# Score products for the row maxima in pairs of half-height tiles, and a final sum over 128 partitions

### What does this kernel compute?

```python
def attention(x, z, Wq, Wkv, Wo):          # x 32x100x128, z 32x1444x64
    Q = (x @ Wq.T).reshape(B, 100, 16, 8)
    KV = (z @ Wkv.T).reshape(B, 1444, 2, 16, 8)
    attn = softmax(einsum('bqhd,bkhd->bhqk', Q, KV[:, :, 0]) * 8 ** -0.5)
    return einsum('bhqk,bkhd->bqhd', attn, KV[:, :, 1]).reshape(B, 100, 128) @ Wo.T

x = x + tanh(g_xattn) * attention(layernorm(x), ctx_512, Wq, Wkv, Wo)
# experts: logits from wqkv; the best two of eight, weighted by their softmax
# expert e: (silu(a) * g) @ w2[e].T   with  a, g = split(x @ w1[e].T)
x = x + tanh(g_ffn) * experts(layernorm(x))
```

### What was edited?

Heads are laid out anew in the products for the maxima: the eight even heads first, whose channels lie in partitions 0 to 63, then the eight odd ones, in partitions 64 to 127. A row group that lies within one half then needs only 64 partitions of the contraction. Six pairs of row groups (t, t+7) are multiplied as two products of 64 rows each, into two banks of the ring; group 6 stays whole. There are still 39 products and 39 maxima, now in 21 uses of the ring instead of 39. In the main loop they stand at positions "a" and "c", at most one use at each. Ahead of the loop, the keys and the values of a later entry are put between the maxima of the first. The last stage holds tokens as 25 rows in each of 128 partitions instead of 32 in 100: x goes to DRAM by pieces during the attention and comes back in the new layout during the expert tiles, and the results are loaded in four parts on two DMA queues instead of eight chunks on one.

```diff
-SM = RT * NC
+WHOLE = (ROWS // 2) // 128
+PAIRS = [(t, t + WHOLE + 1) for t in range(WHOLE)]
+USERS = [(tiles, c) for tiles in PAIRS[:3] + [(WHOLE,)] + PAIRS[3:] for c in range(len(CH))]
+SM = len(USERS)
+PARTS = [(0, 8), (8, 15), (15, 21), (21, 25)]
...
-AHEAD = 13
-MAXES = [(1, 1, 1), (2, 1, 1), (1, 2, 0), (0, 2, 1), (0, 3, 0), (2, 1, 1),
-         (2, 1, 1), (0, 2, 1), (0, 3, 0), (0, 3, 1), (0, 2, 0), (0, 1, 2)]
+AHEAD = 7
+MAXES = [(1, 0, 1), (1, 0, 1), (1, 0, 0), (1, 0, 0), (1, 0, 1), (1, 0, 1),
+         (1, 0, 1), (1, 0, 1), (1, 0, 1), (1, 0, 1), (1, 0, 0), (1, 0, 1)]
...
-FIRST = [("k", 0, 0), ("k", 0, 1), ("x", 0, 0), ("q", 0, 0)] + [("s", 0, n) for n in range(SM)] + [("m", 0, 0)] \
-    + [("k", 1, 0), ("k", 1, 1)] + [("s", 1, n) for n in range(4)] + [("v", 0, 0), ("v", 0, 1)] \
-    + [("s", 1, n) for n in range(4, AHEAD)]
+ASIDE = {10: ("k", 1, 0), 12: ("k", 1, 1), 14: ("v", 0, 0), 16: ("v", 0, 1)}
+FIRST = [("k", 0, 0), ("k", 0, 1), ("x", 0, 0), ("q", 0, 0)] \
+    + [use for n in range(SM) for use in [("s", 0, n)] + ([ASIDE[n]] if n in ASIDE else [])] \
+    + [("m", 0, 0)] + [("s", 1, n) for n in range(AHEAD)]
...
+        pair = use[0] == "s" and len(USERS[use[2]][0]) == 2
+        n = 2 if pair or use[0] in "kv" else 1
...
 def make_scores(b, n):
-                t, c = n // NC, n % NC
-                r = score_rows(t)
+                tiles_, c = USERS[n]
...
-                pe.matmul(ps[0:r, BANKS["s", b, n][0], 0:CH[c]], rows, k_hi[:, b % 2, CO[c]:CO[c] + CH[c]],
-                          start=True, stop=True).then_inc(sm_made, 1)
+                for u, (t, bank) in enumerate(zip(tiles_, BANKS["s", b, n])):
+                    r = score_rows(t)
+                    of = slice(64 * u, 64 * u + 64) if len(tiles_) == 2 else slice(0, 128)
+                    mm = pe.matmul(ps[0:r, bank, 0:CH[c]], block[of, t * 128:t * 128 + r],
+                                   k_hi[of, b % 2, CO[c]:CO[c] + CH[c]], start=True, stop=True)
+                mm.then_inc(sm_made, 1)
...
 def take_max(b, n):
-                dve.tensor_reduce(maxes[0:r, b % 2, t, c:c + 1], ps[0:r, BANKS["s", b, n][0], 0:CH[c]], AX.X,
-                                  ALU.max).then_inc(sm_taken, 1)
+                for t, bank in zip(tiles_, BANKS["s", b, n]):
+                    r = score_rows(t)
+                    dve.tensor_reduce(maxes[0:r, b % 2, t, c:c + 1], ps[0:r, bank, 0:CH[c]], AX.X,
+                                      ALU.max).then_inc(sm_taken, 1)
...
 last stage, SyncE
-            for c in range(NCH):
-                for n in (0, 1):
-                    sp.dma_start(y_in[n][:, c * CB * D:(c + 1) * CB * D].rearrange("q (b d) -> q b d", b=CB),
-                                 y_d[n * TOK + c * CT:n * TOK + (c + 1) * CT].rearrange("(b q) d -> q b d", b=CB)) \
-                        .then_inc(y_back[c], DMA)
+            for p in range(len(PARTS)):
+                sp.dma_start(in_rows(y_in[0], p), by_part(y_d[0:TOK], p)).then_inc(y_back[p], DMA)
...
 last stage, ScalarE
+            for p in range(len(PARTS)):
+                act.dma_start(in_rows(y_in[1], p), by_part(y_d[TOK:2 * TOK], p)).then_inc(y_back[p], DMA)
```

More of the change, by code:

```diff
@@ L53 @@
 NC = len(CH)
-SM = RT * NC
+WHOLE = (ROWS // 2) // 128
+PAIRS = [(t, t + WHOLE + 1) for t in range(WHOLE)]
+USERS = [(tiles, c) for tiles in PAIRS[:3] + [(WHOLE,)] + PAIRS[3:] for c in range(len(CH))]
+SM = len(USERS)
+TAKEN = [0]
+for _tiles, _c in USERS:
+    TAKEN.append(TAKEN[-1] + len(_tiles))
 UNITS = 2 * KT
@@ L67 @@
 NCH = B // CB
+TP = B * NQ // 128
+PARTS = [(0, 8), (8, 15), (15, 21), (21, 25)]
 FT = [(0, 128), (128, 128), (256, 96)]
@@ L189, in lay_out @@
     for use in order:
-        n = 2 if use[0] in "kv" else 1
-        mine = sorted((at + x) % 3 for x in range(n))
+        pair = use[0] == "s" and len(USERS[use[2]][0]) == 2
+        n = 2 if pair or use[0] in "kv" else 1
+        mine = [(at + x) % 3 for x in range(n)]
+        if not pair:
+            mine.sort()
         at += n
         banks[use] = [4 + x for x in mine]
-        before[use] = sorted({held[x] for x in mine if held[x] is not None}, key=order.index)
-        for x in mine:
-            held[x] = use
+        before[use] = sorted({held[x] for x in mine if held[x] is not None},
+                             key=lambda other: (order.index(other[:3]), other[3]))
+        for k, x in enumerate(mine):
+            held[x] = (*use, k if pair else 0)
     return banks, before
@@ L233, in sem @@
             return stack.enter_context(nc.semaphore(name))
-        xs = sb("xs", [NQ, B * D])
+        xs = sb("xs", [128, B * D])
         q_part = sb("q_part", [128, 3, B * NQ], BF16)
@@ L267, in build @@
         hmask = sb("hmask", [128, H], BF16)
+        mask = sb("mask", [128, H], BF16)
         rnk = sb("rnk", [NQ, E])
@@ L308, in build, with by_part, part_of, in_rows @@
         zeros = k_flat[:, w_end:w_end + (E + SPARE) * ROW].rearrange("p (t r) -> p t r", r=ROW)
-        y_in = [k_flat[0:NQ, n * B * D:(n + 1) * B * D] for n in (0, 1)]
+        x_d = nc.dram_tensor("after_attention", [TOK, D], F32).ap()
+        y_in = [k_flat[:, n * TP * D:(n + 1) * TP * D] for n in (0, 1)]
+        def by_part(rows, p):
+            a, z = PARTS[p]
+            return rows.rearrange("(q t) d -> q t d", q=128)[:, a:z, :]
+        def part_of(tile, p):
+            a, z = PARTS[p]
+            return tile[:, a * D:z * D]
+        def in_rows(tile, p):
+            return part_of(tile, p).rearrange("q (t d) -> q t d", d=D)
         def const(name, rows=128):
@@ L337, in build @@
         mask_in = sem("mask_in")
+        mask_ready = sem("mask_ready")
         zeroed = sem("zeroed")
@@ L415, in build @@
         t_y_out = [sem(f"t_y_out{n}") for n in range(SLOTS)]
-        y_back = [sem(f"y_back{n}") for n in range(NCH)]
+        x_out = sem("x_out")
+        x_back = sem("x_back")
+        y_back = [sem(f"y_back{n}") for n in range(len(PARTS))]
         added = sem("added")
@@ L420, in build, with freed @@
         block = stack.enter_context(nc.Block())
-        def freed(eng, kind, b, n):
+        def freed(eng, kind, b, n, half):
             if kind == "s":
-                eng.wait_ge(sm_taken, b * SM + n + 1)
+                eng.wait_ge(sm_taken, b * TAKEN[SM] + TAKEN[n] + half + 1)
             elif kind == "x":
@@ L482, in load_x @@
             def load_x(first, last, done):
-                sp.dma_start(xs[:, first * D:last * D].rearrange("q (b d) -> q b d", d=D),
+                sp.dma_start(xs[0:NQ, first * D:last * D].rearrange("q (b d) -> q b d", d=D),
                              x[first:last].rearrange("b q d -> q b d")).then_inc(done, DMA)
@@ L511, in stacks @@
                         r = (2 * s + u) * HD
-                        dst = q_stack[r:r + HD, par, 0:ROWS].rearrange("p (h n) -> p h n", h=NP)
-                        sp.dma_start(dst[:, :, u * NQ:(u + 1) * NQ],
+                        dst = q_stack[r:r + HD, par, u * HW:(u + 1) * HW].rearrange("p (h n) -> p h n", h=NP)
+                        sp.dma_start(dst,
                                      q_part[64 * u:64 * u + 64, part, b * NQ:(b + 1) * NQ]).then_inc(q_in[par], DMA)
@@ L520, in max_rows, with keep_x @@
                     sp.dma_start(dst, max_row[:, n, :]).then_inc(max_in[b % 2], DMA)
+            def keep_x(c):
+                sp.wait_ge(y_added, (c + 1) * CB)
+                sp.dma_start(x_d[c * CT:(c + 1) * CT].rearrange("(b q) d -> q b d", b=CB),
+                             xs[0:NQ, c * CB * D:(c + 1) * CB * D].rearrange("q (b d) -> q b d", b=CB)) \
+                    .then_inc(x_out, DMA)
             sp.wait_ge(zeroed, 3)
@@ L533, in _ @@
                 max_rows(i + 1)
+                if i % CB == 0 and i >= CB:
+                    keep_x(i // CB - 1)
             sp.wait_ge(st_made, (B - 1) * UNITS)
@@ L539, in _ @@
                 sp.dma_start(w2[0:fr, :, t, :], w2_t[:, f0:f0 + fr, :].rearrange("e f d -> f e d")).then_inc(w_in, DMA)
+            keep_x(NCH - 1)
             sp.wait_ge(zeros_ready, 2)
@@ L557, in load_tile, with load_part @@
                 sp.dma_start(t_row[:, slot, :], rows_d[bass.ds(row, 128), :]).then_inc(t_row_in[slot], DMA)
-            tiles(load_tile)
+            def load_part(s, turn, slot):
+                load_tile(s, turn, slot)
+                if s % 12 == 8 and s < 12 * len(PARTS):
+                    sp.wait_ge(x_out, NCH * DMA)
+                    sp.dma_start(in_rows(xs, s // 12), by_part(x_d, s // 12)).then_inc(x_back, DMA)
+            tiles(load_part)
             for slot in range(SLOTS):
                 sp.wait_ge(t_y_out[slot], len(range(slot, TILES, SLOTS)) * DMA)
-            for c in range(NCH):
-                for n in (0, 1):
-                    sp.dma_start(y_in[n][:, c * CB * D:(c + 1) * CB * D].rearrange("q (b d) -> q b d", b=CB),
-                                 y_d[n * TOK + c * CT:n * TOK + (c + 1) * CT].rearrange("(b q) d -> q b d", b=CB)) \
```

(55 more changed lines are left out.)

### Where does the old version spend its time?

The page is one execution under the profiler, slowest core; times in us unless marked ns, Lnnn a source line. Parts: engine busy times, 40 slices in busy tenths (PEclk is TensorE's granted clock), DMA queues, the critical chain, the costliest instruction groups (busy, mean ns, idle before and its releaser), DMA issues.

```text
span 1375.1 us, 33660 instructions
## 1 busy us (share of the span) xinstructions
PE 1241.9 (90%) x12768; PEld 742.6 (54%) x12768; DVE 987.7 (72%) x2295; ACT 855.7 (62%) x1453; POOL 558.9 (41%) x560
## 2 busy tenths in 40 slices
PE   5899899999999999999999999999999999389990
PEld 1255555555555555555555555555555556267880
DVE  5687777777778777877787787878787875534443
ACT  1267666766766676767776676667677767245550
POOL 6325433432643354335433543364336420424440
PEclk9999999999999999999999999999999999789995
DMA  5766556666666666665666566656666755312215
GB/s 105 94 77 82 71 65 76 82 81 82 94 82 82 82 92 83 80 77 82 88 78 82 77 90 78 82 77 90 77 85 86 96 69 120 91 50 59 59 54 151
DMA packets 95149, 113.74 MB, mean 83 GB/s; under 512 B 38240, under 2 KB 64480, under 8 KB 94862
## 3 DMA queue, kind: packets, MB, share of 16 engines
q1 hardware_dynamic: 89070, 104.03, 54.7%
q0 software_dynamic: 4896, 7.09, 2.4%
q10 hardware_dynamic: 1024, 0.46, 0.1%
HBM read 25.57 MB, written 9.77 MB: 26 GB/s over the span
## 4 chain that ended last, share of the span: by engine, by line
PE 70%; DVE 17%; issue 5%; ACT 3%; DMA 2%; SPq 1%; POOL 1%; ACTq 0%; POOLq 0%; DVEq 0%
PE ps L1455 18%; PE ps L1342 16%; PE ps L1441 16%; DVE maxes L981 12%; PE ps L1507 5%; PE ps L1331 4%; PE ps L1320 4%; PE ps L1518 3%; PE ps L1527 1%; SPq L564 1%; ACT probs L795 1%; DVE stats L966 1%; DVE xs L1022 1%; PE ps L1363 1%; PE ps L1376 0%
## 5 line engine op out<-in xcount | busy, mean ns | idle before, releaser
L981 DVE TENSOR_REDUCE maxes<-ps 128x1 f32<-128x482 f32 (+3 forms) x1248 | 752.5, 649 | 204.9 <-PE ps L1342 199.2
L795 ACT ACTIVATE probs<-ps 128x800 f32<-128x800 f32 (+1 forms) x768 | 616.5, 839 | 211.0 <-PE ps L1441 206.7
L1342 PE MATMUL ps<-k_hi,q_block 128*128 128x482 bf16 (+3 forms) x1248 | 413.0, 381 | 38.3 <-DVE maxes L981 15.7
L1441 PE MATMUL ps<-q_stack,k_stack 98*128 98x200 bf16 (+1 forms) x3072 | 359.1, 250 | 4.5 <-issue 3.4
L1455 PE MATMUL ps<-probs,v_ones 128*32 128x200 f32 x6144 | 344.3, 340 | 4.0 <-issue 3.9
L1441 PEld LDWEIGHTS ps<-q_stack,k_stack 98*128 98x128 bf16 (+1 forms) x3072 | 269.1, 101 | 99.0 <-issue 47.0
L626 POOL TENSOR_TENSOR k_mid<-k_full,k_hi 128x361 bf16<-128x361 f32 x128 | 112.4, 878 | 421.8 <-ACT k_hi L721 421.8
L1455 PEld LDWEIGHTS ps<-probs,v_ones 128*32 128x32 f32 x6144 | 160.7, 109 | 149.9 <-issue 76.6
L1342 PEld LDWEIGHTS ps<-k_hi,q_block 128*128 128x128 bf16 (+1 forms) x1248 | 110.0, 98 | 203.7 <-DVE maxes L981 95.9
L631 POOL TENSOR_TENSOR k_lo<-k_rest,k_mid 128x361 bf16<-128x361 f32 x128 | 112.8, 881 | 10.0
L628 POOL TENSOR_TENSOR k_rest<-k_full,k_hi 128x361 f32<-128x361 f32 x128 | 112.7, 880 | 0.0
(11 more groups left out here) (140 smaller groups left out, 796.4 us busy)
## 6 DMA issues: line engine op xcount, KB each, us to landing
k_stack<-k_hi SPq DMA_DIRECT2D x96, 361.0 KB, 8.7
k_stack<-k_mid SPq DMA_DIRECT2D x64, 361.0 KB, 14.8
ctx<-in_ctx_t SPq DMA_DIRECT2D x64, 180.5 KB, 3.5
k_stack<-k_lo SPq DMA_DIRECT2D x32, 361.0 KB, 17.7
q_stack<-q_part SPq DMA_DIRECT2D x384, 12.5 KB
v_ones<-sorted_rows SPq DMA_DIRECT2D x57, 65.0 KB
k_stack<-expert_out SPq DMA_DIRECT2D x16, 200.0 KB
k_stack<-in_w_t SPq DMA_DIRECT2D x1, 2816.0 KB, 9.3
```

The source lines that it names most:

```text
L795: act.activation(probs[0:r, u % 4, :].rearrange("p (a n) -> p a n", a=2), ps[0:r, 2 * (u % 2):2 * (u % 2) + 2, 0:CT], ACT.Exp).then_inc(ex ...
L981: dve.tensor_reduce(maxes[0:r, b % 2, t, c:c + 1], ps[0:r, BANKS["s", b, n][0], 0:CH[c]], AX.X, ALU.max).then_inc(sm_taken, 1)
L1342: pe.matmul(ps[0:r, BANKS["s", b, n][0], 0:CH[c]], rows, k_hi[:, b % 2, CO[c]:CO[c] + CH[c]], start=True, stop=True).then_inc(sm_made, 1)
L1441: mm = pe.matmul(ps[0:r, 2 * (u % 2) + n // 2, (n % 2) * PW:(n % 2 + 1) * PW], k_stack[0:KROWS, i % 2, hp, at_:at_ + r], q_stack[0:KROWS, ...
```

### How long did it take before?

| | before |
|---|---|
| median of 3 runs | 1381.6 us (1378.6 to 1382.71) |
| profiled execution: its own time, span | 1376.86 us, 1375.1 us |
| TensorE (PE) busy | 1241.9 us, 90% |
| VectorE (DVE) busy | 987.7 us, 72% |
| ScalarE (ACT) busy | 855.7 us, 62% |
| GpSimd (POOL) busy | 558.9 us, 41% |
| chain that ended last | PE 70%, DVE 17%, issue 5%, ACT 3%, DMA 2% |

### What happened to the run time?

Change in run time: +16.7%.

| | before | after |
|---|---|---|
| median | 1382.15 us (1378.6 to 1385.01, 4 runs) | 1613.98 us (1605.15 to 1620.17, 4 runs) |
| ratio of the times | | 1.1674 [1.1611, 1.1736] |
| span of the profiled execution | 1375.1 us | 1603.3 us |
| granted TensorE clock, mean (1 is 2.4 GHz) | 0.977 | 0.931 |
| start to first copy of o_sum | 98.9 us | 116.9 us |

The change made the kernel 17% slower. Of the 228.2 us between the two profiled spans the main loop has 221.8, the part ahead 18.0, and the part behind gives 11.6 back.

What follows compares the result with a forecast made beforehand. The prediction took TensorE to bound the main loop, with VectorE as a 27.6 us floor an entry. Savings of 109 us in the loop, about 5 ahead and about 8 in the last stage sum to 122: 1262 us, range 1215 to 1318.

Steps and rivals of the forecast that it cites:

- The 122 us that it adds up: Whole kernel: total predicted saving, 109 us in the main loop, about 5 ahead of it and about 8 in the last stage.
- TensorE sets the pace: Main loop: TensorE, busy 337 of 351 us, was taken to set the 34.9 us entry; VectorE's 27.6 us was the floor.
- 337 busy of 351 us: Main loop before the change: TensorE's busy time in the profile, from which the prediction said that it sets the pace.
- The waits for banks take some of the gain, fewer uses give some back: Main loop: pairs wait for the previous pair's first maximum, fewer ring uses remove other waits; 3.4 us an entry saved, 31.5 left.
- the strongest to the other side: Main loop: TensorE waits 1.2 us in nine steps, about 1.2 us more an entry, 1410 us; slower had chance 0.05.
- 6 of gaps already there: Main loop: 6 us an entry of existing gaps, subtracted with the 3.6 saved from 10.8 us of waits.
- A pair hides one product, 0.20 us: Main loop: 18 pairs each hide one 0.20 us product, 3.6 us an entry off TensorE; less perfect overlap about 2.5.
- Ahead of the loop, 5 us won: Before the main loop: putting keys and values between the maxima should return about 5 us of VectorE standing still.
- The last stage, 8 us won: Last stage: fewer, longer transfers on two queues, instead of eight behind one, should save about 8 us.

### Why was the prediction wrong?

The prediction was 1262 us, faster; the kernel took 1614 us, 1.167 times the time before. (The 122 us that it adds up, taken from 1381.6, give 1260; the 2 us change nothing.)

**The main cause of the measured outcome is the wait for the ring of three PSUM banks.** A pair of products for the maxima starts only when two of the three banks are free. In a step of the loop pairs have two places, behind the first of two score units ("a") and behind the products with V ("c"), so that only one score unit lies between the pair at "c", which holds the banks, and the next pair at "a". Score units and products with V start only behind the waiting pair, and the other engines run dry. TensorE's idle time over 31 entries rose from 50.9 to 208.6 us. Two parts were measured: with each half-height product claiming one bank, at the same places, the kernel took 1498.0 us, so the double claim costs 116; with these products spread over the old places too it took 1403.9 us, so the places cost 94. Both parts include what the clock lost with them (0.931, 0.952 and 0.973 in the three kernels). The places alone, put on the kernel before, made it 75 us slower (1455.1 against 1380.1). Half height is not the cause: with full-height pairs the kernel took 1631.0 us.

Point by point:

- *TensorE sets the pace, so time taken from it is won.* No run decides whether it set the pace before; it was idle for only 50.9 of 1080.9 us. But the product time that was taken from it was not won. In an entry at full clock, the one of every four with the least small work, it was busy for 32.38 of 32.83 us before, and for 32.70 of 38.40 after, though 18 products now overlap. The modelled busy time of a product with nothing close behind it runs until its result has left (0.38 us, against 0.20 behind another), so the 337 busy of 351 us did not say how much of them could be taken away.
- *The waits for banks take some of the gain, fewer uses give some back; net 3.4 us an entry won.* This is the step that failed, in its sign: an entry went from 34.9 to 42.0 us, 7.2 more (221.8 / 31), of which 5.1 are idle time of TensorE (157.7 / 31). The prediction had named this way, TensorE standing at "a" until VectorE has read the pair of "c", as the strongest to the other side, but made it small: 10.8 us of waits an entry, less 3.6 saved and 6 of gaps already there, 1.2 net and 1410 us. No row shows 6 us of gaps. TensorE's gaps before were 1.4 us an entry (351 - 337.34 us in ten entries), and with that the same sum gives 5.8 us an entry and about 1555 us, an estimate from its own rows. It also counted waits for maxima alone. The trace has another 82.5 us ahead of the products for the maxima for ScalarE's copies of keys and values (34.0 + 28.0 + 20.5), as a pair cannot use the one bank that they leave free; with one bank claimed at a time these waits were 35.9 us (23.7 + 3.7 + 8.5).
- *A pair hides one product, 0.20 us.* The overlap is real: two half-height products take 0.38 us where two full-height ones take 0.57. But the next full-height product starts 0.31 us after the pair began, against 0.41 behind a full-height pair, so a pair saves 0.10 and not 0.20. 18 x 0.10 is 1.8 us an entry, and that light entry takes 40.26 us with full-height pairs and 38.40 with half-height ones, 1.9 less. The page "TensorEngine Tiling (Array Packing)" of the Trainium skill, section "Key Properties", says that different tiles can run in parallel and that a change of the tiling mode drains TensorE. The traces fit both, the first by the 0.38 us, the second by the 0.21 us for which the weights behind a half-height pair wait.
- *TensorE's clock* had no place in the prediction. The granted clock went from 0.977 to 0.931, with stretches at 0.50, that is 1.2 GHz. Before one fall, at 695 us, TensorE had stood 1.06 us ahead of a pair for ScalarE's copy of values, and 0.35 ahead of the next pair. But gaps alone did not do it: full-height pairs, which wait longer, kept 0.970, and full-height single products at the same two places 0.971. Nor did half height alone: half-height single products at the old places had 0.973. The clock was lower only where half height and long waits came together: 0.931 in pairs, 0.952 in single products at the same places, 0.944 in pairs moved from "a" to behind the second score unit. What in half height does it stays open. At full clock half height returns 1.9 us in the light entry, which would be 58 in 31 entries; 17 came (1631.0 to 1614.0), so some 40 us of it, an estimate from these two kernels, went with the clock. The page "TensorE: Matmul & The Clock Gate" of the Trainium skill, section "A second HAM failure mode: psum-queue depth-cycling", tells of a kernel whose frequent short pauses between groups of matmuls, as it cycles through PSUM banks, make the clock swing. Here this holds for half-height pairs (0.931) and hardly for full-height ones, which stand longer (0.970).
- *Ahead of the loop, 5 us won.* This failed too: the first copy of o_sum came 18.0 us later. The first score unit starts at 72.6 instead of 63.7 us, since VectorE takes two maxima every 1.43 us there (one every 0.57 before) and stands 0.20 us ahead of each pair, and since putting keys and values between the maxima still stops it, three times for 2.7 to 3.0 us: they take two banks of the ring as well. The other 9 us are those of the first entry.
- *The last stage, 8 us won.* This part held, by the way it named: the kernel ends 11.6 us sooner after the last copy of o_sum, and takes 17.5 instead of 29.0 us after the last scatter of expert results.

One part is open. Between two products of one score unit, where the program has no wait, TensorE sometimes stops for microseconds; the profile calls it "issue". Below is one stop of the kernel after, and the transfers in the two microseconds from 176.5 on (queue, packets, MB, share of the engines):

```profile
174.49 0.35 PE L1495 MATMUL ps<-q_stack,k_stack 98*128 98x200 bf16 x2
180.68 0.49 PE L1495 MATMUL ps<-q_stack,k_stack 98*128 98x200 bf16 x2 [5.85 <-issue]
...
q1 hardware_dynamic: 92, 0.22, 97.8%
q8 instruction: 1, 0.02, 5.8%
```

Such stops of over 0.8 us sum to 40.3 us (12 of them) after and to 9.6 (4) before, so they are some 31 of the 158 us by which the idle time grew, and as far as the profile shows no wait for a bank. In each of the 16 a packet of the instruction queue shows 2.8 to 3.8 us ahead of the end, as here, and in the 8 us ahead of the stop the data queue took 87% or more of the DMA engines. So TensorE probably waits there for its own instructions, which come late behind data; no run tested it. The three kernels with pairs have 37 to 40 us of such stops, the four with single products 8 to 15; why pairs bring more was not tried.

### What carries over to other kernels?

A product that saves time on an engine is worth nothing where that engine stands, in order, for a buffer: count for each use of a ring how many buffers it needs at once, how many are left, and how much independent work lies between it and the use that frees them. Two banks out of three for nearly every use left hardly anything ahead here; small uses, spread evenly between other work, kept this pipeline fuller than larger, overlapped ones. Price such waits in full, and set against them only those gaps that a row shows: here 6 us of gaps were taken off where the trace had 1.4. A high busy share of TensorE from modelled ends does not say how much of it can be taken away; try what an entry gains when the order alone changes.

### What was not expected of the hardware?

- A half-height pair (64 rows each) and the full-height product behind it: 0.31 us from start to start, against 0.41 for two full-height products. A half-height product alone costs more than a full-height one, 1.0 us an entry in two comparisons at full clock. The score unit behind it starts 0.31 us after it, and the next half-height product starts 0.45 us after that unit (first three lines, half-height single products at the old places); with full height it is 0.21 and 0.35 us (last three, before):

```profile
678.93 0.37 PE L1394 MATMUL ps<-k_hi,q_block 64*128 64x480 bf16 x1
679.24 0.52 PE L1495 MATMUL ps<-q_stack,k_stack 98*128 98x200 bf16 x4
679.69 0.69 PE L1394 MATMUL ps<-k_hi,q_block 64*128 64x482 bf16 x2
...
654.27 0.38 PE L1342 MATMUL ps<-k_hi,q_block 128*128 128x480 bf16 x1
654.48 0.51 PE L1441 MATMUL ps<-q_stack,k_stack 98*128 98x200 bf16 x4
654.83 0.57 PE L1342 MATMUL ps<-k_hi,q_block 128*128 128x482 bf16 x2
```

- Over the same stretch the clock was lower with half-height pairs than with full-height ones, though TensorE's busy share was no lower; a part of that busy time is the slower clock's own. Windows of the kernel after (first line) and with full-height pairs (second):

```profile
300.00:1100.00 800.00, 677.11 (x7053) 359.79 (x7046) 534.78 (x1147) 480.33 (x721) 284.26 (x285) 0.94 0.53 69
```
```profile
300.00:1100.00 800.00, 662.06 (x6957) 369.81 (x6955) 533.65 (x1130) 475.18 (x713) 281.88 (x282) 0.99 0.54 69
```
